# Decoder layer on one core: the residual stream in 7 tiles of 128 tokens over all batches, in place of 8 tiles of 112, one for each batch

**Profiler page.** How to read it: one execution, slowest core, us unless ns; L and a number is a source line. 1 busy time by engine, 2 the same in 40 slices (tenths; PEclk the granted TensorE clock), 3 DMA queues, 4 the chain that set the end, 5 groups by cost and what they waited for, 6 DMA issues and landing times.

```text
span 685.1 us, 11605 instructions
## 1 busy us (share of the span) xinstructions
PE 625.5 (91%) x4489; PEld 457.4 (67%) x4489; DVE 520.8 (76%) x835; ACT 337.4 (49%) x771; POOL 218.2 (32%) x195
## 2 busy tenths in 40 slices
PE   5999999999989996869999999999999999978753
PEld 5699967876777662358859678586785867735321
DVE  1897899899889887553574796987979879777574
ACT  1677665565566666303505346183461734533333
POOL 2143431441243022054161544624346243020110
PEclk9999999999999999879999999999999999998985
DMA  9978592353245523063010101011010110000000
GB/s 299 417 192 184 150 160 48 106 144 88 65 89 138 186 94 101 8 161 34 7 41 7 41 1 48 0 33 30 1 60 0 33 30 1 14 0 14 0 13 28
DMA packets 39919, 52.53 MB, mean 77 GB/s; under 512 B 26010, under 2 KB 30401, under 8 KB 38329
## 3 DMA queue, kind: packets, MB, share of 16 engines
q1 hardware_dynamic: 32377, 34.50, 18.0%
q0 software_dynamic: 7488, 17.29, 10.4%
HBM read 43.25 MB, written 4.16 MB: 69 GB/s over the span
## 4 chain that ended last, share of the span: by engine, by line
PE 47%; DVE 6%; ACT 1%; issue 1%; POOL 0%; DVEq 0%
PE ring L1231 14%; PE ring L1162 7%; PE ring L1249 4%; PE ring L1168 4%; PE s_ps L1198 3%; PE ring L1269 3%; PE ring L1221 3%; PE ring L1150 2%; PE s_ps L1193 2%; PE ring L1184 1%; PE ring L1179 1%; PE ring L1210 1%; DVE w_in L84 1%; DVE hq L89 1%; PE ring L1257 1%
## 5 line engine op out<-in xcount | busy, mean ns | idle before, releaser
L641 PE MATMUL proj_ps<-x_t,w_in 128*128 128x224 f32 x512 | 108.3, 366 | 7.0 <-DMA w_in<-in_w_qk 6.9
L257 POOL DMA_INDIRECT rows_kv<-key_table,row_idx x64 | 64.2, 1003 | 149.7 <-PE ring L1221 95.4
L1231 PE MATMUL ring<-w_in,oc_t 128*112 128x512 f32 x256 | 111.2, 592 | 0.0
L641 PEld LDWEIGHTS proj_ps<-x_t,w_in 128*128 128x128 f32 x512 | 96.5, 194 | 10.9 <-issue 6.9
L838 ACT ACTIVATE prob<-score_ps,smax 112x112 f32<-112x112 f32 x256 | 65.9, 367 | 52.2 <-DVE smax L912 52.2
L1231 PEld LDWEIGHTS ring<-w_in,oc_t 128*112 128x112 f32 x256 | 45.1, 177 | 60.8 <-issue 60.5
L1105 POOL TENSOR_TENSOR w_in<-w_in,up 112x1024 f32<-112x1024 f32 (+1 forms) x14 | 29.0, 2091 | 97.5 <-ACT w_in L1385 97.5
L912 DVE TENSOR_REDUCE smax<-score_ps 112x8 f32<-112x896 f32 x32 | 34.8, 1088 | 17.3 <-PE score_ps L662 16.9
L1389 ACT ACTIVATE up<-w_in,hs 112x1408 f32<-112x1408 f32 x7 | 10.3, 1470 | 69.6 <-DVE hs L1519 69.6
L919 DVE TENSOR_REDUCE ssum<-prob 112x8 f32<-112x896 f32 x32 | 34.3, 1071 | 4.8 <-ACT prob L838 4.8
L135 POOL DMA_INDIRECT raw<-in_w_gate,order x11 | 16.0, 1457 | 67.7 <-ACT summ L159 62.2
(11 more groups left out here) (173 smaller groups left out, 1347.9 us busy)
## 6 DMA issues: line engine op xcount, KB each, us to landing
rows_kv<-in_ctx_t SPq DMA_DIRECT2D x8, 750.0 KB, 5.0
w_in<-in_w_o SPq DMA_DIRECT2D x4, 1024.0 KB, 5.2
w_in<-in_w_qk SPq DMA_DIRECT2D x3, 1024.0 KB, 14.4
raw<-in_w_down POOLq DMA_DIRECT2D x4, 704.0 KB, 7.4
key_table<-key_rows POOLq DMA_DIRECT2D x8, 281.2 KB, 7.1
x_t<-in_x_t SPq DMA_DIRECT2D x4, 448.0 KB, 4.2
x_all<-in_x SPq DMA_DIRECT2D x1, 1792.0 KB, 11.7
out<-x_all SPq DMA_DIRECT2D x8, 224.0 KB, 2.2
```

What stands on the lines that cost most here:

```text
L257: pool.indirect_dma_start(rows_kv[half][:, t, :], None, table[:], bass.IndirectOffsetOnAxis(row_idx[:, b * NT + t:b * NT + t + 1], 0))\
L641: mm = pe.matmul(r[:, i * 2 * T:(i + 1) * 2 * T], wqk[:, j, 2 * e + i, c, :], x_t[pair % 2][:, c, :], start=(c == 0), stop=(c == DC - 1))
L1231: mm = pe.matmul(r[0:T, :], oc_t[:, h].rearrange("p g q -> p (g q)"), wvo[:, h, :], start=(h == 0), stop=(h == NH - 1))
```

**Timings so far.**

| | before |
|---|---|
| median of the timed executions | 685.72 us (685.47 to 686.79) |
| profiled execution, its own time | 686.94 us |
| its span in the profile | 685.1 us |
| TensorE matmul busy | 625.5 us (91%), 4489 instructions |
| VectorE busy | 520.8 us (76%), 835 instructions |
| ScalarE busy | 337.4 us (49%), 771 instructions |
| GpSimd busy | 218.2 us (32%) |
| mean granted TensorE clock | 0.965 of full speed |

**Computes.**

```python
# x: (8, 112, 512), ctx_2048: (8, 375, 512), itok_BxS_0_1023: (8, 112)
def attn(x):                       # differential attention, softmax of two score sets
    out = einsum('bhqk,bhkd->bhqd', attn1 - lam * attn2, v)
    return out.transpose(0, 2, 1, 3).reshape(B, S, D_MODEL) @ o_w.T

def xattn(q, kv, seg_id):
    kv_c = kv @ W_kvc
    q_c = q @ W_dq
    q_nope = q_c @ W_uq            # 16 heads x 128
    q_rope = rope(q_c @ W_qr)      # 16 heads x 64
    good = (k_ids <= qs) & (k_ids >= qs - LOOKBACK)
    scores = where(good, scores, NEG)
    return einsum('bhqk,bkhd->bqhd', softmax(scores), v).reshape(b, lq, H * HD) @ W_o

def ffn(x):                        # each row of x and of t has its own fp8 scale
    qx, sx, sc = reorder_quantize_x(x.reshape(B * S, H), up_reorder_index)
    t = silu(qlinear(qx, ..., w_gate)) * qlinear(qx, ..., w_up)
    qt, st, sct = reorder_quantize_x(t, down_reorder_index)
    return qlinear(qt, ..., w_down).reshape(B, S, H)

x = layernorm(x + attn(x))
x = layernorm(x + xattn(x, ctx_2048, itok_BxS_0_1023))
x = layernorm(x + ffn(x))
```

**Modification.** The 896 tokens of all batches are taken as 7 tiles of 128 tokens (NF = 7). The residual stream, its norms, both joins, the feed-forward and the store of the output go by these tiles; attention and queries still go by batches of 112 tokens. What passes from one to the other goes through rings: `o_t` holds 512 tokens, `xb_t` (the turned input of the queries) and `oc_t` (the outputs of the cross-attention) 256 tokens. Where a batch crosses the end of a ring, its matmuls and copies are split in two parts. In the second stage the work on tiles lies one turn later: turn b joins tile b-1, makes the gate and up products of tile b-2 and the down product of tile b-3. Buffers were placed anew for this: `ysum` shares the bytes of the rounding's `xy`, and the constants of the feed-forward are spread over 128 partitions.

```diff
+NF = B * T // P
...
-        x_full = keep("x_all", [P, B, D])
-        x_all = x_full[0:T]
+        x_all = keep("x_all", [P, NF, D])
...
-            o_t = [sb(f"o_t{k}", [P, NJ, T]) for k in range(4)]
+            O_RING = 4 * P
+            o_t = sb("o_t", [P, NJ, O_RING])
...
                 if pair > 0 and i < 4:
-                    return "J", (2 * pair - 4 + i,)
+                    tile = 2 * pair + i - 5
+                    return ("J", (tile,)) if pair > 1 or tile == 0 else None
...
-                def join_heads(b):
-                    pair, e = divmod(b, 2)
+                def join_heads(k):
+                    pair, e = divmod((P * k + P - 1) // T, 2)
                     pe.wait_ge(o_out, PER_PAIR * (pair + 1) - 1 + e)
-                    r = bank("J", b)
+                    r, at = bank("J", k), P * k % O_RING
                     for j in range(NJ):
-                        mm = pe.matmul(r[0:T, :], o_t[b % 4][:, j, :], w_out[:, j, :],
+                        mm = pe.matmul(r[:, :], o_t[:, j, at:at + P], w_out[:, j, :],
                                        start=(j == 0), stop=(j == NJ - 1))
                     mm.then_inc(fill, 1)
...
-                    act.activation(o_t[b % 4][:, j, :], o_ps[:, 0:T], ACT.Copy).then_inc(o_out, 1)
+                    at = T * b % O_RING
+                    first = min(T, O_RING - at)
+                    ins = act.activation(o_t[:, j, at:at + first], o_ps[:, 0:first], ACT.Copy)
+                    if first < T:
+                        ins = act.activation(o_t[:, j, 0:T - first], o_ps[:, first:T], ACT.Copy)
+                    ins.then_inc(o_out, 1)
...
+            PAST = 2 * P
+            hid = early[:, 0:F]
+            xq = early[:, F:F + D // 2].bitcast(BF16)
+            windowed = early[0:T, F + D // 2:F + D // 2 + B * NG]
+            xq_t = early[:, F + D // 2 + B * NG:F + D + B * NG].bitcast(BF16).rearrange("p (c t) -> p c t", c=DC)
...
-            xb_t = sb("xb_t", [P, DC, T])
+            xb_t = sb("xb_t", [P, DC, PAST])
...
-            oc_t = sb("oc_t", [P, NH, NG, GQ])
-            windowed = sb("windowed", [T, B * NG])
-            mask_rows = mask[:].rearrange("t g k -> t (g k)")
+            oc_t = sb("oc_t", [P, NH, PAST])
...
+            ysum = xy
...
-                keys, ahead, ffn = b + 1 < B, b + 2 < B, b > 0
+                keys, ahead, join, ffn, down = b + 1 < B, b + 2 < B, b > 0, b > 1, b > 2
                 if b < 0:
                     return (("XT", "A"), ("QC", "A"), ("QR", "DD"), ("QN", "AAAA"), ("KT", "AAA"),
                             ("XT1", "A"), ("QC1", "A"), ("QR1", "DD"), ("QN1", "AAAA"))
                 if b == B:
                     return (("XQ", "A"), ("G0", "DD"), ("G1", "DD"), ("G2", "DD"), ("HT", "AAA"), ("DN", "D"))
-                return (("PT", "AA"), ("KT", "AAA" * keys), ("HT", "AA" * (b > 1)), ("PV", "AAAA"), ("DN", "D" * (b > 1)),
-                        ("XT", "A" * ahead), ("XQ", "A" * ffn), ("QC", "A" * ahead), ("G0", "DD" * ffn), ("G1", "DD" * ffn), ("G2", "DD" * ffn), ("Y", "D"), ("QR", "DD" * ahead), ("QN", "AAAA" * ahead),
-                        ("HT1", "AA" * (b == LAST)), ("DN1", "D" * (b == LAST)))
+                return (("PT", "AA"), ("KT", "AAA" * keys), ("HT", "AA" * down), ("PV", "AAAA"), ("DN", "D" * down),
+                        ("XT", "A" * (b + 2 < NF)), ("XQ", "A" * ffn), ("QC", "A" * ahead), ("G0", "DD" * ffn),
+                        ("G1", "DD" * ffn), ("G2", "DD" * ffn), ("Y", "D" * join), ("QR", "DD" * ahead),
+                        ("QN", "AAAA" * ahead), ("HT1", "AA" * (b == LAST)), ("DN1", "D" * (b == LAST)))
...
-                def turn_x(b, name, batch):
+                def turn_x(b, name, tile):
                     r = bank(b, name)
                     for c in range(DC):
-                        mm = pe.transpose(r[:, c * T:(c + 1) * T], x_all[:, batch, c * P:(c + 1) * P], ident[0:T, 0:T])
+                        mm = pe.transpose(r[:, c * P:(c + 1) * P], x_all[:, tile, c * P:(c + 1) * P], ident[:])
                     mm.then_inc(fill, 1)
-                def make_qc(b, name, xt):
+                def make_qc(b, name, batch, xt):
                     r = bank(b, name)
-                    stored(b, xt)
+                    stored(*xt)
+                    at = T * batch % PAST
+                    first = min(T, PAST - at)
                     for j in range(2):
-                        for c in range(DC):
-                            mm = pe.matmul(r[:, j * T:(j + 1) * T], wdq[:, c, j * P:(j + 1) * P], xb_t[:, c, :],
-                                           start=(c == 0), stop=(c == DC - 1))
+                        for to, tokens in ((0, slice(at, at + first)), (first, slice(0, T - first))):
+                            for c in range(DC if to < T else 0):
+                                mm = pe.matmul(r[:, j * T + to:j * T + to + tokens.stop - tokens.start],
+                                               wdq[:, c, j * P:(j + 1) * P], xb_t[:, c, tokens],
+                                               start=(c == 0), stop=(c == DC - 1))
                     mm.then_inc(fill, 1)
...
                 def join_heads(b):
-                    r = bank(b, "Y")
+                    r, at = bank(b, "Y"), P * (b - 1) % PAST
                     stored(b, "PV", 3)
                     for h in range(NH):
-                        mm = pe.matmul(r[0:T, :], oc_t[:, h].rearrange("p g q -> p (g q)"), wvo[:, h, :], start=(h == 0), stop=(h == NH - 1))
+                        mm = pe.matmul(r[:, :], oc_t[:, h, at:at + P], wvo[:, h, :], start=(h == 0), stop=(h == NH - 1))
                     mm.then_inc(fill, 1)
...
-                            mm = pe.matmul(r[0:T, 0:width], xq_t[:, c, :], w[:, c, at:at + width],
+                            mm = pe.matmul(r[:, 0:width], xq_t[:, c, :], w[:, c, at:at + width],
                                            start=(c == 0), stop=(c == DC - 1))
...
-                            mm = pe.matmul(r[0:T, :], hq_t[:, c, :], down_w[:, c, :], start=(c == 0),
...
                 for b in range(B + 1):
                     if b < B:
                         turn_probs(b)
                         if b + 1 < B:
                             turn_keys(b, b + 1)
-                        if b > 1:
-                            pe.wait_ge(hq_set, b - 1)
+                        if b > 2:
+                            pe.wait_ge(hq_set, b - 2)
                             for k, (first, end) in enumerate(HT_CHUNKS):
                                 turn_hidden(b, k, first, end)
                         attend(b)
-                        if b > 1:
+                        if b > 2:
                             down(b, HT_CHUNKS)
-                    if b + 2 < B:
+                    if b + 2 < NF:
                         turn_x(b, "XT", b + 2)
                     if b + 1 < B:
                         scores(b, b + 1, (b - 1, "QR" if b else "QR1"))
-                    if b > 0:
+                    if b > 1:
                         turn_rounded_x(b)
                     if b + 2 < B:
-                        make_qc(b, "QC", "XT")
-                    if b > 0:
+                        make_qc(b, "QC", b + 2, (min(b, NF - 3), "XT"))
+                    if b > 1:
                         for n in range(NCH):
                             gate_up(b, n)
-                    if b < B:
+                    if 0 < b < B:
                         join_heads(b)
                     if b + 2 < B:
...
                 def store_outputs(b):
-                    oc = oc_t[:].rearrange("p h (s e) q -> p s e h q", e=2)
+                    at = T * b % PAST
+                    if at + T <= PAST:
+                        oc = oc_t[:, :, at:at + T].rearrange("p h (s e q) -> p s e h q", e=2, q=GQ)
+                        for k in range(2):
+                            for odd in range(2):
+                                store(b, "PV", 2 * k + odd, oc[:, 4 * k:4 * k + 4, odd], width=4 * T, u=4, w=GQ)
+                        return
                     for k in range(2):
                         for odd in range(2):
-                            store(b, "PV", 2 * k + odd, oc[:, 4 * k:4 * k + 4, odd], width=4 * T, u=4, w=GQ)
+                            act.wait_ge(fill, filled(b, "PV", 2 * k + odd))
+                            src = ring_bank(b, "PV", 2 * k + odd)[:, 0:4 * T].rearrange("p (s h q) -> p s h q", s=4, q=GQ)
+                            for n in range(4):
+                                to = at + GQ * (8 * k + 2 * n + odd)
+                                cut = min(max(PAST - to, 0), GQ)
+                                if cut > 0:
+                                    ins = act.activation(oc_t[:, :, to:to + cut], src[:, n, :, 0:cut], ACT.Copy)
+                                if cut < GQ:
+                                    ins = act.activation(oc_t[:, :, to + cut - PAST:to + GQ - PAST], src[:, n, :, cut:GQ],
```

(132 more changed lines are left out.)

88 lines of the change are left out of this document (45 added, 43 removed).

**Effect.** Faster: a run takes 1.8% less time than it did.

The changed kernel takes 673.66 us (median of 672.39 to 673.79) against 685.6 us before (685.72 in the table of the kernel before, with one timed execution fewer): ratio 0.9821, 95% interval 0.9801 to 0.984. That is 12 us faster where 19.5 were forecast, and just above the range of 659.5 to 673.0. The two profiled executions lie 14.5 us apart (spans 685.1 and 670.6 us), since the profiled one of before took 686.94 us, more than its median, and the one of after 672.39 us, the lowest of its four.

A forecast was written before the change was run, and what follows sets the result against it. TensorE was taken to bound the second stage. In us, 26.7 for tiles plus 1 for transposes, less 0.9 (first join), 5.5 (splits) and 1 (turn 0), gave 20, taken as 19.5: 666.2 us, range 659.5 to 673.0.

The forecast's parts named there:

- What bounds the kernel: Second stage: TensorE sets the time, busy for all 40 us of a 40 us stretch, VectorE for 33.7.
- an eighth of the work on tiles: Both joins, gate and up, down: seven tiles of 128 tokens cost an eighth less than eight of 112, 26.7 us together.
- the turn that lost its join: Turn 0 of the second stage: without the join that covered VectorE, TensorE waits 1 us more.
- The split of the query product: Compressed queries of batches 2, 4 and 6: 16 more instructions each, paced by the weight load, cost some 5.5 us.
- Gate and up: Feed-forward products in the second stage: one tile less takes off 5.75 us, in full.
- The small transposes: Small transposes: one tile of work less saves about 1 us.
- The first join: First join, in a stage where VectorE is nearly as full: 3 of its 3.9 us come off.
- The fear of a slower kernel: Five full turns: VectorE's norms and rounding become the limit, 5 us wait each, about 691 us; slower given chance 0.03.

**Why the prediction was right in its direction and too high in its gain.**

- **What bounds the kernel.** The prediction had TensorE as the limit of the second stage (one turn for each batch, the first called turn 0) and let an eighth of the work on tiles come off the end. This held, and it is the cause of the 12 us (673.66 against 685.6 us, ratio 0.9821): the instructions of the cross-attention join took 592 ns with 128 tokens as with 112, so that this join went from 111.2 to 97.3 us, gate and up from 46.0 to 40.2, down from 24.6 to 21.4, the first join from 31.5 to 27.1. These are 27.3 us; 5.2 us of split products and 6.7 us lost to the turn without a join, told next, leave 15.4, where the traces differ by 14.5 us and the medians by 12.

- **The step that failed: the turn that lost its join.** The prediction priced this at 1 us, from a place without a join where TensorE had waited 0.96 us. It cost 6.7 us: with a join of 13.76 us put back in turn 0 the kernel took 680.46 us, turn 0 was 10.48 us longer and turn 1 was 3.40 us shorter, so taking the join out had given 7.1 us. With the join, VectorE had 13.7 us more to do its softmax and mask work and to copy the rotary queries out of the banks that TensorE needs next. Without it, TensorE stood for 2.50 us at the end of turn 0 and for 0.56 us in turn 1, and for 0.45 us in turn 0 on ScalarE's copy of the compressed queries; some 0.3 us of turn 0 are left without a cause. Two things made this place unlike the one it was priced by. First, GpSimd rotates keys in the same microseconds, and VectorE's normalising and mask work took 7.24 us in place of 4.41. It was as slow in turn 0 of the kernel before (7.31 us), where the join hid it; with seven eighths of that rotation left out, the four operations took 4.41 us, TensorE waited 0.68 us, and the kernel took 669.06 us. Second, behind the wait the granted clock was 0.50 for about 7 us, which costs 2.8 us (the 3.40 us of turn 1 less its wait of 0.56); the 0.96 us wait had no such fall behind it. With the rotary copies put ahead of the mask work, both went: turns 0 and 1 were 5.97 us shorter, the clock stayed at 1.00, and the kernel took 669.42 us.

- **On the contention.** The mask work ran 0.5 to 1.0 us longer for each operation beside the rotation, while the copies out of the result banks took 3.22 us for eight with the rotation beside them and without. The Trainium skill, "SBUF — State Buffer", section "SBUF: two separate sides", says that GpSimd and VectorE share a pair of ports which one instruction holds alone, for VectorE's operations with two inputs in SBUF or in a two-port mode. The trace agrees for the operations with two inputs and for the copies; whether the comparison with one input (0.69 us became 1.65) ran in such a mode, no run here shows.

- **On the clock.** The stretches around that wait show 0.50 and 1.00 of full speed, with values between only where a change falls within a stretch. The Trainium skill, "TensorE: Matmul & The Clock Gate", section "What's actually happening", has only two rates, 1.2 and 2.4 GHz, chosen by how busy TensorE has been. The trace agrees: the fall stands at the wait of 2.50 us, and it went with the wait.

- **The split of the query product: right, but for a slip in its sum.** The product that makes the compressed queries of batches 2, 4 and 6 is cut in two where the batch crosses the end of the ring. The prediction had 16 instructions more for each of them at about 124 ns, since it took the weight load and not the columns to set their pace, and put 5.5 us; 48 instructions at 124 ns are 5.95. The trace has 5.2 us: 32 instructions in 3.72 us against 16 in 1.99. One of the three cost nothing as things stood, for turn 0 ended in a wait: with a ring of 224 tokens, which no batch crosses, turns 2 and 4 were 1.73 and 1.72 us shorter, turn 0 the same, and the kernel took 669.54 us. The trace has 32 loads of 128 columns in 3.65 us, 114 ns each, though they serve only 64 or 48 moving columns. The Trainium skill, "TensorE: Matmul & The Clock Gate", section "LDWEIGHTS (loading the stationary operand)", has the time of this load go with its columns; by its formula an estimate is 107 ns for 128 of them. The trace's 114 ns agrees in kind.

- **Smaller terms.** Gate and up were put at 5.75 us, the sum of two groups' busy time over eight; the two alternate and each is counted to its end, while from the start of the one block to the next work it is 4.75 us, and that is what a turn loses: 1 us too much. The small transposes were put at 1 us; those left have 128 columns and take a little longer, so that their three groups went from 15.0 to 14.6 us busy and 0.4 us remained. The first join was put at 3 us of its 3.9: in the first stage the last scores began 2.7 us earlier than before, 0.7 of which was there at the first scores already, so 2 to 3 us is what the traces give. Turn 0 began 3.95 us earlier; the set-up ahead of it was at half clock for 10.2 us before and for 6.8 us after, so this is not the join alone.

- **The fear of a slower kernel** (VectorE's chain as the limit of the full turns) did not come true: full turns 3 and 5 took 42.81 and 42.37 us against 42.70, with TensorE busy in all of it. VectorE became the limit only in the turn that had become short.

- **The account.** From the start of turn 0 to the end the traces differ by 10.6 us where the terms of the forecast gave 17.3. Of the 6.7 us between them, 5.7 are the turn that lost its join (6.7 us against 1), 1.0 the gate and up products, and 0.6 the transposes; the splits, all three counted in full, give 0.3 back, and 0.3 us stay unassigned. With the copies put first and the splits taken away together, the kernel took 661.46 us, 12.2 us below the changed kernel, where the turns gave 11.2.

**What to carry to other kernels.**

When a change takes work away from the engine that sets the pace, look at the turn that becomes shortest: add up what the other engine must do between the same two points, with the durations of that very place, where a third engine may run beside it. Work that covered another engine's chain is worth its time less that chain's surplus, and a wait that appears can cost a slower clock behind it as well: here 2.50 us of waiting brought 2.8 us more, and 0.68 us none. For a span of alternating groups take start to start from the timeline, not the sum of their busy times.

**What the runs showed of the hardware.**

- A wait of TensorE of 2.50 us in work that was dense otherwise was followed by about 7 us at half clock and cost 2.8 us beyond itself; a wait of 4.30 us was followed by the same; waits of 0.68 and 0.96 us were followed by none. In the tail, a wait of 2.21 us, 3 us behind one of 1.66 us, was followed by 3.4 us at half clock.
- Elementwise work of VectorE took up to 2.4 times as long beside GpSimd's (0.69 us became 1.65), and GpSimd's in turn 2.13 us where it took 1.27 beside copies from the result banks.
- In float32, an instruction with 112 moving columns took 0.124 us, and one with 16 to 96 of them 0.116 us: splitting a product nearly doubled its time (1.99 to 3.72 us).
